# First experts: token numbers scattered in place of rows, rows gathered tile by tile

**Profile.** How to read it: one execution, slowest core, us unless ns; L and a number is a source line. 1 busy time by engine, 2 the same in 40 slices (tenths; PEclk the granted TensorE clock), 3 DMA queues, 4 the chain that set the end, 5 groups by cost and what they waited for, 6 DMA issues and landing times.

```text
span 751.3 us, 26532 instructions
## 1 busy us (share of the span) xinstructions
PE 683.8 (91%) x10978; PEld 576.1 (77%) x10978; DVE 431.5 (57%) x1382; ACT 291.2 (39%) x971; POOL 261.7 (35%) x399
## 2 busy tenths in 40 slices
PE   5798898898959896999999999999999799999996
PEld 4466666576959885788887878888887698999995
DVE  3768875877405323657675766665766454444443
ACT  1444434434004322545544544443544244333321
POOL 2345544556530012013342425252423252222215
PEclk9689986999768997999999999999999899999999
DMA  7999999000024430000000000000040266666562
GB/s 207 313 282 332 285 286 231 2 2 13 25 77 138 135 109 8 4 11 3 18 8 21 11 17 15 14 14 14 11 144 10 82 203 223 210 212 223 196 221 60
DMA packets 83687, 82.48 MB, mean 110 GB/s; under 512 B 5600, under 2 KB 73408, under 8 KB 80624
## 3 DMA queue, kind: packets, MB, share of 16 engines
q1 hardware_dynamic: 78192, 74.00, 31.9%
q0 software_dynamic: 2912, 6.03, 2.4%
q10 hardware_dynamic: 2464, 0.76, 0.5%
HBM read 49.45 MB, written 35.64 MB: 113 GB/s over the span
## 4 chain that ended last, share of the span: by engine, by line
PE 56%; DVE 2%; issue 1%; DMA 1%; another core or an unknown queue 1%; ACT 0%; POOL 0%; SPq 0%; DVEq 0%; POOLq 0%
PE bank L1900 6%; PE quad L1758 6%; PE quad L1882 5%; PE quad L1884 5%; PE bank L1783 4%; PE pair L1720 3%; PE bank L1807 3%; PE bank L1820 2%; PE quad L1764 2%; PE pair L1722 2%; PE pair L1721 2%; PE bank L1823 2%; PE bank L1810 2%; PE pair L1745 2%; PE bank L1789 2%
## 5 line engine op out<-in xcount | busy, mean ns | idle before, releaser
L2157 DVE TENSOR_TENSOR h_masked<-quad,const 128x1536 f32<-128x1536 f32 (+2 forms) x66 | 112.5, 1704 | 68.0 <-PE quad L1764 46.1
L1994 ACT ACTIVATE f_sa<-quad 128x256 f32<-128x256 f32 (+1 forms) x115 | 40.1, 351 | 95.0 <-PE quad L1884 78.1
L2271 DVE TENSOR_TENSOR f_hid<-f_sa,quad 128x256 f32<-128x256 f32 (+1 forms) x115 | 43.0, 379 | 53.3 <-ACT f_sa L1994 52.1
L1882 PE MATMUL quad<-f_xT,wall 128*128 128x256 f32 (+1 forms) x190 | 51.5, 354 | 3.7 <-DVE f_hid L2271 3.6
L1900 PE MATMUL bank<-wall,f_hid 128*128 128x128 f32 x390 | 50.7, 277 | 1.1 <-DVE f_hid L2274 0.9
L1900 PEld LDWEIGHTS bank<-wall,f_hid 128*128 128x128 f32 x390 | 47.8, 192 | 3.7 <-DVE f_hid L2274 2.8
L1884 PE MATMUL quad<-f_xT,wall 128*128 128x256 f32 (+1 forms) x190 | 50.4, 347 | 0.0
L2380 POOL DMA_INDIRECT moe_slots<-g_pay,g_slot x28 | 28.3, 1010 | 58.1 <-DVE g_pay L2125 40.8
L1758 PE MATMUL quad<-h_qk 32*128 32x128 f32 x1024 | 47.1, 299 | 0.0
L1783 PE MATMUL bank<-h_qk,h_state 32*32 32x128 f32 x1024 | 45.6, 274 | 1.5 <-issue 1.2
L1971 ACT ACTIVATE h_gT<-bank 128x128 f32<-128x128 f32 x64 | 17.7, 277 | 73.7 <-PE bank L1810 73.7
(11 more groups left out here) (415 smaller groups left out, 1892.8 us busy)
## 6 DMA issues: line engine op xcount, KB each, us to landing
wall<-moe_w SPq DMA_DIRECT2D x23, 1088.0 KB, 5.1
moe_slots<-blank SPq DMA_DIRECT2D x16, 1024.0 KB, 9.8
moe_slots<-blank SPq DMA_DIRECT2D x2, 2112.0 KB, 19.5
wall<-in_experts_dram SPq DMA_DIRECT2D x1, 4120.0 KB, 21.0
e_w<-in_experts_dram SPq DMA_DIRECT2D x15, 257.5 KB, 2.9
moe_slots<-blank SPq DMA_DIRECT2D x1, 1984.0 KB, 13.0
moe_slots<-e_yg SPq DMA_DIRECT2D x7, 256.0 KB, 2.5
f_xg<-moe_slots SPq DMA_DIRECT2D x12, 132.0 KB, 4.2
```

What stands on the lines that cost most here:

```text
L1882: pe.matmul(up_bank(n, f)[:, 0:s], w[:, F1 + TAIL1 + f * P:F1 + TAIL1 + (f + 1) * P], x_of(n)[:, 0:s], start=True, stop=True)
L1994: act.activation(sa[g % 3][:, 0:s], up_bank(n, f)[:, 0:s], ACT.Silu).then_inc(f_sa, 1)
L2157: dve.tensor_tensor(masked[k % 4][:, :, a * P:z * P], quad[:, :, a * P:z * P], cst("causal")[:, None, a * P:z * P].to_broadcast([P, HPG, ( ...
L2271: dve.tensor_tensor(hid[n % 2][:, f, 0:s], sa[g % 3][:, 0:s], up_bank(n, f)[:, T1:T1 + s], ALU.mult)\
```

**Old kernel.**

| what | value |
|---|---|
| profiled execution | 753.43 us, span 751.3 us |
| TensorE busy, mean granted clock | 683.8 us (91%), 0.932 |
| VectorE, ScalarE, GpSimd busy | 431.5, 291.2, 261.7 us |
| bytes moved by DMA | 82.48 MB, of it 35.64 MB written to HBM |
| DMA busy by tenths, 40 slices | 7999999000024430000000000000040266666562 |
| PEclk by tenths, 40 slices | 9689986999768997999999999999999899999999 |

**Task.**

```python
def _L0_ffn_ref(h, router_w, w1, b1, w2, b2):   # D=128, F=256, E=16
    x = h.reshape(-1, d)                        # 2048 tokens
    assign = jnp.argmax(x @ router_w, axis=-1)
    w = sigmoid(logit of the chosen expert)
    hh = gelu(x @ w1[e] + b1[e])                # e = assign, per token
    out = (hh @ w2[e] + b2[e]) * w
...
x = x + ga * rwkv6_attention(layernorm(x))      # layer 0
x = x + gb * _L0_ffn_ref(layernorm(x), ...)
x = x + ga * hla_attention(layernorm(x))        # layer 1
x = x + gb * top2_of_4_experts(layernorm(x))
```

**Modification.** The scatter now writes token numbers (four bytes) to a table in DRAM, which is set to zero by one transfer. The rows themselves are stored in order, a step at a time, and GpSimd gathers each tile's rows in the loop with a ring of eight buffers. The results of all 31 tiles have places of their own and go to a tensor of their own. The batches of the router become steps 0-2, 3-4, 5-6 and 7; the order in the drain changes on VectorE, GpSimd and TensorE. The token count of the expert phase is one VectorE reduction and one matmul in place of 16 matmuls; its warm-up matmuls become 2 in place of 6. The core of the diff:

```diff
-BATCHES = ((0, 4), (4, 6), (6, 7), (7, 8))
+BATCHES = ((0, 3), (3, 5), (5, 7), (7, 8))
...
-                        sp.dma_start(regions[s, k], blank[:, 0:1, 0:C].to_broadcast([P, E0, C])).then_inc(s_slab[g], 16)
...
+            sp.dma_start(t["moe0_tokens"].rearrange("(p k) o -> p (k o)", p=P), zeros[:, :]).then_inc(s_table, 16)
...
+            for n in range(CHUNKS):
+                sp.wait_ge(s_nmod, n * 4 + 4)
+                sp.dma_start(h_rows[:, :, n, :], h_bc[:, :, n, :]).then_inc(s_hout, 16)
...
-                    pool.indirect_dma_start(out=t["moe0_slots"], out_offset=bass.IndirectOffsetOnAxis(
-                        ap=slot[:, c:c + 1], axis=0), in_=h_all[:, c, :], in_offset=None).then_inc(s_sent, 16)
+                    pool.indirect_dma_start(out=t["moe0_tokens"], out_offset=bass.IndirectOffsetOnAxis(
+                        ap=slot[:, c:c + 1], axis=0), in_=tok[:, c:c + 1], in_offset=None).then_inc(s_sent, 16)
...
-            steps(dve, front, step, (statistics, last_but_one, normalise, place_last_but_one, output, moe_input,
+            steps(dve, front, step, (statistics, normalise, last_but_one, output, place_last_but_one, moe_input,
...
-            steps(pool, front, step, (send_first, deviation, send_second, gated_heads, send_third, add, moe_deviation,
-                                      send_last))
+            steps(pool, front, step, (send_first, deviation, gated_heads, add, moe_deviation, send_last))
... (expert phase)
             sp.wait_ge(s_sent, 16 * TILES)
-            for g, (a, b) in enumerate(LOADS):
-                sp.dma_start(xg[:, a:b, :], firsts[:, a:b, :]).then_inc(s_x[g], 16)
+            for g, (a, b) in enumerate(((0, 4), (4, E0))):
+                sp.dma_start(xi[:, a:b], firsts[:, a:b], allow_slow_non_contiguous=True).then_inc(s_xi[g], 16)
...
+            pool.wait_ge(s_hout, 16 * CHUNKS)
+            for n in range(ALL):
+                if n < E0:
+                    pool.wait_ge(s_xi[0 if n < 4 else 1], 16)
+                else:
+                    pool.wait_ge(s_xi[2 + n - E0], 16)
+                if n >= RING:
+                    pool.wait_ge(e_xt, n - RING + 1)
+                pool.indirect_dma_start(out=xg[:, n % RING, :], out_offset=None, in_=t["moe0_h"],
+                                        in_offset=bass.IndirectOffsetOnAxis(ap=xi[:, n:n + 1], axis=0))\
+                    .then_inc(s_x[n % RING], 16)
...
+            dve.tensor_reduce(total[:, :], oh[:, :, :].rearrange("p c e -> p e c"), AX.X, ALU.add).then_inc(s_total, 1)
...
-                if n >= E0:
-                    dve.wait_ge(s_out[(n - E0) // HALF], 16)
-                dve.tensor_copy(yg[:, n % E0, :], down(n % DEPTH)).then_inc(e_y, 1)
+                dve.tensor_copy(yg[:, n, :], down(n % DEPTH)).then_inc(e_y, 1)
...
-            for n in range(TILES):
-                last = pe.matmul(bank[7][:, 0:E0], cst("ones"), oh[:, n, :], start=False, stop=(n == TILES - 1))
-            last.then_inc(s_cnt, 1)
+            pe.wait_ge(s_total, 1)
+            pe.matmul(bank[7][:, 0:E0], cst("ones"), total[:, :], start=False, stop=True).then_inc(s_cnt, 1)
...
-            for _ in range(6):
+            for _ in range(2):
                 pe.matmul(bank[5][:, 0:2 * P], cst("ident"), const[:, 0:2 * P], start=True, stop=True)
```

More of the change, by code:

```diff
@@ L41 @@
 REGION = BATCH * SEQ
-SLOTS = E0 * REGION + (2 * EXTRA0 + 1) * P
-BATCHES = ((0, 4), (4, 6), (6, 7), (7, 8))
-SLABS = ((0,), (1, 2), (3, 4), (5, 6, 7))
+SLOTS = (E0 + EXTRA0) * P
+TABLE0 = E0 * REGION + (EXTRA0 + 1) * P
+BATCHES = ((0, 3), (3, 5), (5, 7), (7, 8))
 W0 = 2 * F0 + 3
@@ L336, in rwkv_phase @@
         s_roh, s_rank, s_place, s_rlg, s_slot = sem("s_roh"), sem("s_rank"), sem("s_place"), sem("s_rlg"), sem("s_slot")
-        s_slab = [sem(f"s_slab{g}") for g in range(len(SLABS))]
+        tok = sb("r_tok", [P, TILES], U32)
+        zeros = sb("r_zeros", [P, TABLE0 // P], U32)
+        s_table = sem("s_table0")
         s_nst, s_nrstd, s_nmod = sem("s_nst"), sem("s_nrstd"), sem("s_nmod")
@@ L391, in _ @@
                          blank[TAIL1:P, 0:1, 0:C].to_broadcast([P - TAIL1, E1_LIVE, C])).then_inc(s_w2, 16)
[L392 to L395, removed]
-                        sp.dma_start(regions[s, k], blank[:, 0:1, 0:C].to_broadcast([P, E0, C])).then_inc(s_slab[g], 16)
[L397 to L400, removed]
+            sp.dma_start(t["moe0_tokens"].rearrange("(p k) o -> p (k o)", p=P), zeros[:, :]).then_inc(s_table, 16)
+            sp.dma_start(wall[:, :, :], t["experts0"].rearrange("e p n -> p e n")).then_inc(s_wall, 16)
             slots = t["moe1_slots"].rearrange("(q k p) n -> k p q n", k=2, p=P)
@@ L572, in source @@
             def source(k, c):
-                if k < 2:
+                if c < 12:
                     return lg[:, c, :]
@@ L599, in place_of @@
                 dve.wait_ge(s_rank, k + 1)
-                ranked = bank[3 if k == 0 else 1][:, 0:count * E0].rearrange("p (c e) -> p c e", e=E0)
+                ranked = bank[3 if k < 2 else 1][:, 0:count * E0].rearrange("p (c e) -> p c e", e=E0)
                 dve.tensor_tensor(places[:, at, :], ranked, oh[:, at, :], ALU.mult).then_inc(s_place, 1)
@@ L627, in step @@
                                       tp[:, :, 0:1].to_broadcast([P, N >> (m + 1), 1 << m]), ALU.mult).then_inc(s_r, 1)
-                    if i == CHUNKS - 1 and m == 0:
-                        chosen(1, range(8, 10))
                     if tail and m == 0:
@@ L634, in step @@
                     if i == CHUNKS - 1 and m == 5:
-                        chosen(1, range(10, 12))
-                        one_hot(1)
+                        chosen(2, range(10, 12))
                     if m == 4:
-                        if i == CHUNKS - 2:
+                        if i == 5:
                             place_of(0)
+                        if i == 7:
+                            place_of(1)
                         if tail:
@@ L648, in step @@
                     input_statistics(*REST)
-                if i == CHUNKS - 3:
-                    chosen(0, range(8))
+                if i == 4:
+                    chosen(0, range(0, 6))
                     one_hot(0)
+                if i == 6:
+                    chosen(1, range(6, 10))
+                    one_hot(1)
                 scores = pair[:, :].rearrange("p (u n) -> p u n", u=4)
@@ L717, in front @@
                 pool.memset(blank[:, :, :], 0.0).then_inc(s_set, 1)
-                pool.wait_ge(s_set, 2)
+                pool.memset(zeros[:, :], 0).then_inc(s_set, 1)
+                pool.wait_ge(s_set, 3)
                 deviations(*FIRST)
@@ L756, in slots_of @@
                 pool.tensor_copy(slot_bc[:, :, a:b].rearrange("p b c -> p c b"), place_cb[:, a:b, :]).then_inc(s_slot, 1)
-                for g, slabs in enumerate(SLABS):
-                    if a <= slabs[0] < b:
-                        pool.wait_ge(s_slab[g], 16 * (2 * len(slabs) + (g == len(SLABS) - 1)))
+                if k == 0:
+                    pool.wait_ge(s_table, 16)
+                    pool.wait_ge(s_set, 5)
                 pool.wait_ge(s_slot, k + 1)
@@ L791, in step @@
                     deviations(*REST)
-                if i == CHUNKS - 2:
+                if i == 5:
                     slots_of(0)
                     send(range(0, 2))
-                if i == CHUNKS - 1:
-                    send(range(2, 6))
+                if i == 6:
+                    send(range(2, 4))
+                if i == 7:
+                    send(range(4, 6))
+                    slots_of(1)
+                    send(range(6, 8))
                 if tail:
@@ L800, in send_first @@
             def send_first(n, q):
[L801 to L808, removed]
+                send(range(8, 10))
             def send_last(n, q):
-                send(range(10, 12))
                 slots_of(2)
-                send(range(12, 14))
+                send(range(10, 14))
                 slots_of(3)
                 send(range(14, 16))
-            steps(pool, front, step, (send_first, deviation, send_second, gated_heads, send_third, add, moe_deviation,
-                                      send_last))
+            steps(pool, front, step, (send_first, deviation, gated_heads, add, moe_deviation, send_last))
             pool.wait_ge(s_iter, CHUNKS + 1)
@@ L1071, in ranks_before @@
                 a, b = BATCHES[k]
-                out, first, count = bank[3 if k == 0 else 1], a * BATCH, (b - a) * BATCH
+                out, first, count = bank[3 if k < 2 else 1], a * BATCH, (b - a) * BATCH
                 pe.wait_ge(s_const, 16)
@@ L1120, in step @@
                     elif m == 2:
-                        keep_busy(3, 3)
-                    if i == CHUNKS - 2 and m == 2:
+                        keep_busy(3, 1)
+                    if i == 5 and m == 2:
                         ranks_before(0)
                         ranks(0)
+                    if i == 7 and m == 2:
```

(74 more changed lines are left out.)

45 lines of the change are left out of this document (18 added, 27 removed).

**Predicted.** The prediction placed the effect in the kernel's first half, with GpSimd's gathers just keeping pace and capping the loop's gain. It summed 755.9 - 3 (fill) - 3 (handover) - 3 (loop) to roughly 747.5 us, range 741.5 to 754.

**Outcome.** The edit cost 2.1% of the run time.

The kernel became slower: 769.01 us median (766.26 to 772.89, ten runs) against 754.16 us for the kernel before on the same chips (748.21 to 758.22, ten runs). The ratio is 1.0207 with a 95% interval of 1.0169 to 1.0245. The profiled execution took 773.27 us.

The account below looks back on a forecast made before the run.

Parts of the forecast that it names:

- the fill: End of the recurrent steps: without writing blank rows, some of TensorE's stall and slow clock goes, estimated 3 us.
- the handover: From recurrent steps to first experts: one reduced count and shorter warm-up start transposes near 223 us, not 230.80; 3 us kept.
- the loop: First experts' loop: 8.1 us of VectorE waiting for stored results, partly felt by TensorE, goes with own places; gains 3 us.
- GpSimd's own pace: Experts' loop: a gather takes about 1.25 us, so 31 take 39 us, just keeping pace and capping the gain.
- The named rival: Handover: second load of token numbers takes over 10 us, gathers start late, no fill time returns; about 760 us; slower 0.07.

Follow-up runs that it names:

- the small parts alone: The changed kernel with token numbers, ordered store and gathers undone, rows scattered into blank-filled regions and loaded by SyncE; 749.66 us, ratio 0.9844 to the kernel before.
- rows back, with gathers: The changed kernel with rows scattered and loaded by SyncE again, plus 31 GpSimd gathers in the loop that nobody uses; 766.65 us, ratio 1.0169 to the kernel before.

**Why the prediction was wrong.**

It forecast a gain of 1.1%, 3 us each from the fill, the handover and the loop (which from 755.9 us makes 746.9, not the 747.5 that it names); the kernel became 2.1% slower, beyond its range. Two costs were missing, 8.8 and 12.5 us, and both come from moving the rows by small indirect transfers of GpSimd.

**The main cause, first half: the token numbers land late.** The expert phase can't begin before the last scatter has landed. With rows it began 3.25 us after the end of the last scatter instruction, with numbers of four bytes 12.02 us after, and from 218 to 226 us of that the windows show every engine and the DMA queues idle. Written 64 bytes apart, still four bytes each, the numbers landed as fast as rows (3.14 us), and the kernel was 0.5% slower than before in place of 2.1% (ratio 1.0051, 763.56 us). Side by side their marks came at about 25 ns a number, an estimate from 768 numbers in 18.99 us. The prediction took the scatter of numbers as no dearer than that of rows and gave no term to its landing: this is the first step that failed, 8.8 us.

**The main cause, second half: the gathers hold up the other engines.** The prediction priced a gather by GpSimd's own pace, 1.25 us, and concluded that 31 of them keep pace and only cap the gain. The pace was right: 0.95 us and 0.30 us between two. But while they come back to back, the other engines are late, with no wait in the program that accounts for it: VectorE copied the first finished product out 8.1 us after TensorE's record of it ends, where this is 0.04 us without gathers, and many instructions of SyncE took 0.70 us. TensorE then stood still for 5.07 us. Gathers whose rows nobody reads, added to the kernel with rows scattered again, lengthened its loop from 44.12 to 56.75 us and took its ratio from 0.9844 to 1.0169. Gathers of four bytes a row cost the kernel before as much as gathers of 64 KB (loop 51.6 and 51.08 us in place of 44.06), so the bytes don't matter. This is the second step that failed, and the larger: 12.5 us. What the engines and the gathers share was not shown, nor whether it is the issuing of a gather's 128 pieces or their moving that disturbs. The Trainium skill, in "SBUF — State Buffer", section "Who interferes with whom", knows one shared thing, a port pair of VectorE and GpSimd. The traces don't fit that as the whole cause, since SyncE was held up too, and ScalarE took up products as late as 9.3 us.

Added up on the path from the last scatter to the last result: 52.0 us with neither, +12.5 by the gathers, +8.8 by the landing, is 73.3; measured 78.0. The 4.7 us that are left lie in the handover: 9.15 us from the first matmul to the first transpose, against 4.54 with rows and unused gathers, while both loops take 56.8 us. There the first gather waits until 232.94 us for token numbers whose load was issued at 227.79. That this load is their cause was not shown: with the numbers in rows of 64 bytes the handover took 5.66 us, but the loop 60.4. Issuing all loads of token numbers ahead of the weights changed the path by under 1 us.

**The fill, expected to give back 3 us: in line with the runs, not shown by itself.** The 18.65 MB are gone, but in the profile after the last scatter ended at 215.82 us and not 214.91. The profiles of the experiments say more. In the six kernels with the fill the sixth of the eight steps was normalised (end of GpSimd's `nrstd`) at 168.7 to 174.5 us, mean 172.7; in the four without it at 167.7 to 170.1 us, mean 168.9. That is 3.8 us, with one kernel with the fill as early as those without. The last scatter ended at 214.9 to 223.6 us (mean 217.9) and at 212.9 to 218.9 us (mean 215.2). These kernels differ in more than the fill, so its share isn't settled. It would have been too little in any case.

**The handover, expected to give 3 of 8 us: right in size.** From the first matmul to the first transpose it took 9.15 us in place of 12.64, 3.5 less, with the load of token numbers in it. With rows loaded by SyncE it took 4.6, 8.0 us less than before: the 8 us were there, and in the changed kernel the way by token numbers and gathers took 4.5 of them.

**The loop, expected to gain 3 us by places for all results: the wait did vanish, the gain did not come.** VectorE's 8.1 us of waiting for stores are gone from the waits. With rows loaded as before but own places the loop still took 44.12 us against 44.06, so taking that wait away gained the loop nothing: there TensorE waited 2.67 us for the rows of a later tile instead, and its granted clock was 0.79 in that stretch.

**The named rival, a load of token numbers over 10 us with an end at 760 us, didn't happen** as told: these loads landed in 4.3 to 5.4 us. The time of 760 us lay nearer to the outcome than the forecast, but by another mechanism. The lateness was one step ahead, in the write and not in the read of the numbers. The chance of 0.07 for slower was far too small: the price of a gather had been read from GpSimd's own row alone, and the landing of the scatter from no row at all.

**What to carry to other kernels.**

A scatter isn't done when its instruction or its last packet is: read the time from the last scatter to the first instruction that waits for it, and keep small numbers that separate descriptors write apart (64 bytes here) rather than side by side. Indirect DMAs that GpSimd issues back to back in a tight loop had a price for the other engines here that their own row doesn't show, with 64 KB as with 0.5 KB each: compare, tile by tile, when an operand is finished and when the next engine takes it up. Pair the two by their place in the program's order; the copy behind a hole can belong to a much older product than the last one before it. What remains good of a mixed change is found by undoing its largest part: the small parts alone gained 1.6%.

**What the runs showed of the hardware that had not been expected.**

- 768 numbers of four bytes, scattered side by side to DRAM, gave their completion marks over 18.99 us, up to 9.30 us behind the last packet; with 64 bytes between them the last mark came 0.42 us behind it.
- During back-to-back gathers 12 to 19 of SyncE's register operations took over 0.4 us (0.7 as a rule), where none did without them in the first 320 us. VectorE began its first copy of a result 8.1 us (after) and 11.0 us (rows back, with gathers) behind the recorded end of the product, where it is 0.04 us without gathers. TensorE stood still for 5.1 and 8.0 us, and the granted clock was 0.60 and 0.50 to 0.57 in the stretches around the end of the hole.
- GpSimd's DRAIN at the end of the phase waited for the landing of its transfers: 13.07 us in place of 4.30, with its end 0.71 us behind the last mark in both kernels.
